# Transformer blocks and the feed-forward, router and query stage behind them, run as one stage

## What was changed

The two stages become one, `core_phase`, with one set of tensors, semaphores and PSUM banks; there is no end of a stage between them. The large tensors of the blocks lie in the memory of `left` and `right`, and several buffers of the mixing part are reused. The second norm of the last block (the items from `LAST` on) is not turned back to columns: VectorE applies its gain from rows of the vector (`lns`), and adds the result to `h` in place, while the bias was added to `h` by GpSimd at the start of the stage. Steps 16 and 17 are replaced by a written-out order, in which the first two chunks of the feed-forward and router stand between the last item's products; these products use two banks of the ring, and the other two hold `pH` and `pL`. The router's decision is computed once for all chunks. The query projection alternates between two pairs of banks, each chunk has its own buffer of parts, and the stage ends without waiting for the last two chunks' stores. The operands of sequence 1 are loaded before the attention begins; the semaphores of the merged stage are cleared at the start of the attention stage.

```diff
+LAST = ITEMS - NC
+FULL_STEPS = STEPS_BEFORE + NC * LOOPS
 def steps(eng, body):
     for s in range(STEPS_BEFORE):
@@ -272,15 +276,67 @@
     with eng.Fori(0, LOOPS) as l:
         for s in range(STEPS_BEFORE, STEPS_BEFORE + NC):
             body(s, l)
-    for s in range(STEPS_BEFORE + NC * LOOPS, ITEMS + 2):
+    for s in range(FULL_STEPS, ITEMS):
         body(s, 0)
...
+        left_f, right_f = words(g["left"]), words(g["right"])
+        w1 = grid(left_f[:, 0:KD * FF], KD)
+        H = grid(left_f[:, 2048:2048 + KF * CH], KF)
+        w2 = grid(left_f[:, 6144:6144 + KF * D], KF)
+        mix = grid(right_f[:, 0:KD * CH], KD)
+        a1 = grid(right_f[:, 1024:1024 + KD * CH], KD)
+        X1T = grid(right_f[:, 2048:2048 + KD * T], KD)
+        s1 = grid(right_f[:, 6144:6144 + KD * CH], KD)
+        s2 = grid(right_f[:, 7168:7168 + KD * CH], KD)
...
+        early_parts = mixing[:, 4096:7168].bitcast(BF16).rearrange("p (i s k t) -> p i s k t", i=2, s=SPLIT, k=KD)
+        part = [early_parts[:, 0], early_parts[:, 1], g["parts"][:, 0], g["parts"][:, 1]]
...
+        pH = ring[0]
+        pL = ring[1][:, 0:NT * EXPERTS0].rearrange("p (t e) -> p t e", e=EXPERTS0)
+        pF = ring[1][:, 256:257]
+        pQ = [[pN[:, 2 * k:2 * k + 2, :].rearrange("p a b -> p (a b)") for k in range(KD)], [ring[0][:, :], ring[1][:, :]]]
+        pE = [ring[2], ring[3]]
...
+        def into_h(s):
+            return s - 2 >= LAST
...
+        def late_bank(r):
+            return ring[2 + r % 2]
...
             def stored(c):
                 sp.wait_ge(s_p3, c + 1)
                 for s in range(CH // SEQ):
                     sp.dma_start(g["qparts"][c * CH // SEQ + s].rearrange("i k p t -> p (i k) t"),
-                                 part[:, c % 2, :, :, s * SEQ:(s + 1) * SEQ].rearrange("p i k t -> p (i k) t")).then_inc(s_st[c % 2], 16)
+                                 part[c][:, :, :, s * SEQ:(s + 1) * SEQ].rearrange("p i k t -> p (i k) t")).then_inc(s_st[c], 16)
             stored(0)
+            sp.wait_ge(s_full, PRODUCTS)
+            sp.wait_ge(s_s2, ITEMS)
+            sp.wait_ge(s_n, 2 * ITEMS)
             sp.wait_ge(s_st[0], 16 * CH // SEQ)
             operands_loaded(sp, g, 0)
-            for c in range(1, NC):
+            stored(1)
+            operands_loaded(sp, g, 1)
+            for c in range(2, NC):
                 stored(c)
-            for i in range(2):
-                sp.wait_ge(s_st[i], 16 * CH // SEQ * NC // 2)
...
+            sp.wait_ge(s_st[1], 16 * CH // SEQ)
...
+                if ln2(s) and not into_h(s):
+                    pe.wait_ge(s_xn2, NC * l + s - 1)
+                    pe.wait_ge(s_x1, s + NC * l)
+                    to_columns(pe, pR, xn[1], ident).then_inc(s_r2, 1)
...
+            def late_product(r, n_k, lhsT, rhs, ready=None):
+                bank = late_bank(r)
+                pe.wait_ge(s_free, r + (1 if r < END + 2 else 3))
+                for k in range(n_k):
+                    if ready:
+                        ready(k)
+                    last = pe.matmul(bank[:, :], lhsT(k), rhs(k), start=(k == 0), stop=(k == n_k - 1))
+                last.then_inc(s_full, 1)
+            def late_w1(f):
+                late_product(END + f, KD, lambda k: w1[:, k, f * P:(f + 1) * P], lambda k: X1T[:, k, (NC - 1) * CH:NC * CH])
+            def late_w2(m):
+                late_product(END + KF + m, KF, lambda k: w2[:, k, m * P:(m + 1) * P], lambda k: H[:, k, :],
+                             None if m else lambda k: pe.wait_ge(s_h, KF * (ITEMS - 1) + k + 1))
...
+            def hidden(c):
+                pe.wait_ge(s_fx, c + 1)
                 if c:
-            def hidden(c):
-                pe.wait_ge(s_x, c + 1)
-                if c == 0:
-                    pe.wait_ge(s_w, 48)
-                if c:
-                    pe.wait_ge(s_sq, c)
+                    pe.wait_ge(s_fre, c)
+                else:
+                    pe.wait_ge(s_fw, 48)
+                    pe.wait_ge(s_free, RING + END)
...
+            n = norms_before(ITEMS)
+            pe.wait_ge(s_s1, ITEMS)
+            to_rows(s1, n)
+            xf_transposed(0, 0)
+            hidden(0)
+            logits(0)
+            pe.wait_ge(s_xn1, ITEMS)
+            to_columns(pe, pR, xn[0], ident).then_inc(s_r1, 1)
+            pe.wait_ge(s_s2, ITEMS - 1)
+            to_rows(s2, n + 1)
+            pe.wait_ge(s_x1, ITEMS)
+            for f in range(KF // 2):
+                late_w1(f)
+            down(0, n + 2)
+            for f in range(KF // 2, KF):
+                late_w1(f)
+            xf_transposed(0, 1)
+            late_w2(0)
+            hidden(1)
+            logits(1)
+            late_w2(1)
+            pe.wait_ge(s_s2, ITEMS)
+            pe.wait_ge(s_fha, 1)
+            to_rows(s2, n + 2)
+            down(1, n + 3)
+            xf_transposed(0, 2)
+            hidden(2)
+            logits(2)
+            down(2, n + 3)
+            xf_transposed(0, 3)
+            hidden(3)
+            logits(3)
+            down(3, n + 3)
...
+                if c >= 2:
+                    pe.wait_ge(s_qr1, c - 1)
                 for k in range(KD):
-                    last = pe.matmul(pQ[k], wq[:, 0, k, :], xT[:, c % 2, k, :], start=True, stop=True)
+                    last = pe.matmul(pQ[c % 2][k], wq[:, 0, k, :], xT[:, c % 2, k, :], start=True, stop=True)
                 last.then_inc(s_q, 1)
...
+            columns_copied(0)
+            hidden_relu(0)
+            x1_copied(ITEMS - 1, NC - 1)
+            for f in range(KF):
+                h_made(ITEMS - 1, f, late_full(END + f))
+                if 1 <= f <= TPC:
+                    xf_row(0, 1, f - 1)
+            columns_copied(1)
+            f_made(ITEMS - 1, 0, late_full(END + KF))
+            hidden_relu(1)
+            rows_normalised(0, 2)
+            f_made(ITEMS - 1, 1, late_full(END + KF + 1))
+            gaps_raised(0)
+            columns_copied(2)
+            hidden_relu(2)
+            rows_normalised(0, 3)
+            columns_copied(3)
+            hidden_relu(3)
+            gaps_raised(1)
...
             for c in range(NC):
                 act.wait_ge(s_q, c + 1)
-                if c >= 2:
-                    act.wait_ge(s_st[c % 2], 16 * CH // SEQ * (c // 2))
                 for k in range(KD):
-                    last = act.activation(part[:, c % 2, 0, k, :], pQ[k], ACT.Copy)
+                    last = act.activation(part[c][:, 0, k, :], pQ[c % 2][k], ACT.Copy)
                 last.then_inc(s_p1, 1)
                 if c + 1 < NC:
                     query_columns_copied(c + 1)
-                act.wait_ge(s_r1, c + 1)
-                act.activation(part[:, c % 2, 1, :, :], rest[:, :, :], ACT.Copy).then_inc(s_p2, 1)
+                act.wait_ge(s_qr1, c + 1)
+                act.activation(part[c][:, 1, :, :], rest, ACT.Copy).then_inc(s_p2, 1)
...
+            pool.wait_ge(s_ln, 32)
+            for c in range(NC):
+                hc = h[:, c * TPC:(c + 1) * TPC, :]
+                pool.tensor_tensor(hc, hc, lnb[:, :].unsqueeze(1).to_broadcast([P, TPC, D]), ALU.add).then_inc(s_lb, 1)
...
+            with pool.Fori(0, LAST) as i:
+                for j in range(2):
+                    block_rstd(2 * i + j + 1)
+                tables_prepared(i)
+            block_rstd(2 * LAST + 1)
+            for i in range(LAST, ITEMS):
+                tables_prepared(i)
+            slots_prepared(g["xe"][SLOTS:SLOTS + CAP, :], CAP)
+            for c in range(NC):
+                for n in range(2 * (LAST + c) + 2, min(2 * (LAST + c) + 3, 2 * ITEMS) + 1):
+                    block_rstd(n)
+                front_rstd(0, c)
+            for c in range(NC):
+                front_rstd(1, c)
...
+            def gained(c):
+                for j in range(TPC):
+                    last = dve.scalar_tensor_tensor(xn[1][:, j, :], pN[:, j, :], mv[:, j, 0:1], lns[:, :], ALU.subtract, ALU.mult)
+                last.then_inc(s_xn2, 1)
+                dve.wait_ge(s_xn2, LAST + c + 1)
+                dve.sem_inc(s_nf, 1)
+            def into_rows(c, n):
+                dve.wait_ge(s_rs, n)
+                dve.wait_ge(s_lb, c + 1)
+                for j in range(TPC):
+                    t = c * TPC + j
+                    last = dve.scalar_tensor_tensor(h[:, t, :], xn[1][:, j, :], rstd[:, j:j + 1], h[:, t, :], ALU.mult, ALU.add)
+                last.then_inc(s_fhb, 1)
+                dve.wait_ge(s_fhb, c + 1)
+                counted(0, c)
+                aggregate(0, c)
...
+            link = Chain(dve, s_dve, chain_at(ITEMS, 0)).link
+            n = norms_before(ITEMS)
+            first_sum(ITEMS, 0)
+            first_norm(ITEMS, 0, link, n + 1)
+            second_sum(ITEMS, 0)
+            squared(0)
+            ranked(0)
+            second_norm(ITEMS, 0, link, n + 2)
+            into_rows(2, n + 2)
+            rows_added(0)
+            counted(1, 0)
+            squared(1)
+            ranked(1)
```

(204 more changed lines are left out.)

929 lines of the change are left out of this document (384 added, 545 removed).

## The program it belongs to

```python
def reference(x, ...):
    h = embed(x)                                   # [8, 256, 256]
    h = h + blocks(_layernorm(h))
    h = h + ffn0(_layernorm(h))
    h = h + attention1(_layernorm(h))              # q = x per head @ Wq, used as query, key and value
    h = h + experts1(_layernorm(h))

def blocks(x):
    for i in range(4):
        residual = x
        q, k, v = (x @ W[i] + b[i] for W, b in ((Wq, bq), (Wk, bk), (Wv, bv)))
        Q, K = elu(q) + 1.0, elu(k) + 1.0
        KV = sum(K * v, axis=1); Ksum = sum(K, axis=1)
        V = Q * KV / (Q * Ksum + 1e-06)
        a = gelu(gelu(V @ Wo[i] + bo[i]))
        x = _ln(a + residual, ln1_s[i], ln1_b[i])
        residual = x
        h = gelu(x @ W1[i] + b1[i])                # 256 -> 1024
        f = gelu(h @ W2[i] + b2[i])                # 1024 -> 256
        x = _ln(f + residual, ln2_s[i], ln2_b[i])
    return x

def ffn0(x):
    out_shared = square(relu(x @ Ws1)) @ Ws2
    prob = trunc(softmax of the top 2 of x @ Wr)   # 8 experts; nonzero only where a weight is 1
    return out_shared + experts weighted by prob
```

## Where the time went without the edit

| what | value |
|---|---|
| device time, median of 3 runs | 1364.64 us (1362.53 to 1365.74) |
| span of the profiled execution, which is its own time in the profile | 1361.2 us, 15556 instructions |
| TensorE matmul busy | 1145.9 us (84%) |
| TensorE weight loads busy | 634.1 us (47%) |
| VectorE busy | 688.7 us (51%) |
| ScalarE busy | 602.7 us (44%) |
| GpSimd busy | 302.8 us (22%) |
| mean granted TensorE clock | 0.920 |

### Its profile

How to read it: one execution, slowest core, us unless ns; L and a number is a source line. 1 busy time by engine, 2 the same in 40 slices (tenths; PEclk the granted TensorE clock), 3 DMA queues, 4 the chain that set the end, 5 groups by cost and what they waited for, 6 DMA issues and landing times. The chain is left out here.

```text
span 1361.2 us, 15556 instructions
## 1 busy us (share of the span) xinstructions
PE 1145.9 (84%) x4506; PEld 634.1 (47%) x4506; DVE 688.7 (51%) x1935; ACT 602.7 (44%) x995; POOL 302.8 (22%) x314
## 2 busy tenths in 40 slices
PE   5649999999999999999999885665987877868872
PEld 4424444444444444444444433441554445446661
DVE  2245645664556455644564513636878854522221
ACT  3335554555455544554455222351674553014431
POOL 5000100000000000000000001107001765427774
PEclk9769999999999999999999896885998878889996
DMA  3200110221012200112011102055743216138997
GB/s 92 95 0 0 43 66 8 74 74 42 4 61 81 73 19 23 66 50 96 9 43 43 43 0 79 1 116 116 123 71 62 102 54 208 63 113 170 181 232 125
DMA packets 56755, 99.57 MB, mean 73 GB/s; under 512 B 10327, under 2 KB 37555, under 8 KB 56440
## 3 DMA queue, kind: packets, MB, share of 16 engines
q1 hardware_dynamic: 37544, 55.94, 15.4%
q0 software_dynamic: 19152, 42.92, 12.2%
HBM read 55.33 MB, written 53.00 MB: 80 GB/s over the span
## 5 line engine op out<-in xcount | busy, mean ns | idle before, releaser
L418 PE MATMUL b_ring<-b_H,b_w 128*128 128x512 f32 x512 | 224.8, 592 | 0.0
L418 PE MATMUL b_ring<-b_X1T,b_w 128*128 128x512 f32 x512 | 223.5, 595 | 0.0
L612 POOL TENSOR_TENSOR b_rstd<-b_veps,b_mhalf 128x4 f32<-128x4 f32 x32 | 32.6, 1019 | 707.0 <-DVE b_veps L69 707.0
L418 PE MATMUL b_ring<-XT,b_wqkv 128*128 128x512 f32 x384 | 174.8, 599 | 7.0 <-DMA b_wqkv<-in_wqkv 7.0
L418 PEld LDWEIGHTS b_ring<-b_X1T,b_w 128*128 128x128 f32 x512 | 96.5, 191 | 116.3 <-issue 109.5
L418 PEld LDWEIGHTS b_ring<-b_H,b_w 128*128 128x128 f32 x512 | 96.1, 190 | 115.2 <-issue 115.2
L568 ACT ACTIVATE b_H<-b_ring,b_cur 128x512 f32<-128x512 f32 x128 | 88.0, 687 | 76.9 <-PE b_ring L418 69.8
L418 PEld LDWEIGHTS b_ring<-XT,b_wqkv 128*128 128x128 f32 x384 | 71.5, 193 | 85.8 <-issue 78.1
L669 DVE RECIPROCAL b_rec<-b_den 128x1024 f32<-128x1024 f32 x16 | 104.9, 6553 | 0.6
L1773 DVE TENSOR_REDUCE a_nmax<-a_pA 128x2 f32<-128x512 f32 x128 | 84.8, 687 | 31.7 <-PE a_pA L1469 29.6
L543 ACT ACTIVATE b_ffo<-b_ring,b_cur 128x512 f32<-128x512 f32 x32 | 22.0, 687 | 170.1 <-PE b_ring L418 170.1
(11 more groups left out here) (309 smaller groups left out, 1799.9 us busy)
## 6 DMA issues: line engine op xcount, KB each, us to landing
xe<-b_nil POOLq DMA_DIRECT2D x16, 1284.0 KB, 5.3
x_rows<-xe SPq DMA_DIRECT2D x32, 321.0 KB, 3.9
b_w<-in_w SPq DMA_DIRECT2D x8, 1024.0 KB, 5.2
x_wt<-in_wexp SPq DMA_DIRECT2D x16, 384.0 KB, 4.4
b_wqkv<-in_wqkv SPq DMA_DIRECT2D x4, 768.0 KB, 4.6
qparts<-f_part SPq DMA_DIRECT2D x8, 384.0 KB, 5.0
right<-qparts SPq DMA_DIRECT2D x16, 192.0 KB, 4.8
left<-qparts SPq DMA_DIRECT2D x16, 192.0 KB, 5.1
```

What stands on the lines that cost most here:

```text
L418: last = pe.matmul(bank[:, :], lhsT(k), rhs(k), start=(k == 0), stop=(k == n_k - 1))
L612: pool.tensor_tensor(rstd[:, :], veps[:, :], mhalf[:, :], ALU.pow).then_inc(s_rs, 1)
```

## Timing with the edit

Faster: a run takes 2.8% less time than it did.

| what | before | after |
|---|---|---|
| device time, median | 1364.83 us (1362.53 to 1365.74, 4 runs) | 1325.38 us (1323.88 to 1327.17, 4 runs) |
| ratio, 95% interval | | 0.9715 [0.9701, 0.9729] |
| span of the profiled execution | 1361.2 us | 1325.5 us |
| TensorE matmul busy | 1145.9 us (84%) | 1137.3 us (86%) |
| VectorE busy | 688.7 us | 687.0 us |

What follows compares the result with a forecast made beforehand. TensorE bounds the blocks; from their last steps on, a four-engine chain sets the time. Attention 41 us earlier, less 1.5 for clearing semaphores, gives 1364.6 - 39.5 = 1325 us, range 1316 to 1336 us.

Steps and rivals of the forecast that it cites:

- main statement: From the blocks' last steps on, a chain across TensorE, ScalarE, VectorE and GpSimd sets the time, not the products.
- an attention 39.5 us earlier: Attention's first product: 41 us less than 925.46, of which clearing semaphores may take 1.5; 39.5 us is the whole forecast gain.
- Flag at 841 us: Routing flag: last products end about 6 us later, at 816 us, then 25 us of remaining work; flag 35 us earlier.
- From the flag to the attention: End of the merged stage: flag at about 841 us, stage end at about 884, with ScalarE's 8.26 us store wait gone.
- the 1.5 us for clearing semaphores: At the start of attention, clearing all semaphores may take 1.5 us of the 41 us gained.
- SyncE sets the end at 884 us: End of the merged stage: SyncE issues one more set of operands ahead of the last stores, setting the end there.
- Later stages only start earlier: Stages from the attention on should only start earlier; no further gain or loss was counted.
- The way to the other side, the woven products at half the clock: Woven products' 14.96 + 13.90 us double without a full ring, in-order waits return 14 us: 1368 us; slower 0.02.

## Looking back

### Why the prediction came true, and where its steps missed

The prediction was 1325 us, between 1316 and 1336, and 1325.4 us was measured. Its main statement held: a chain across four engines behind the last items, not the products, is what the change shortens. Two of its steps missed. That the number came out within 1 us is partly luck: two errors cancelled ahead of the flag, and of the sum, an attention 39.5 us earlier, 38.1 us were measured.

**The main cause.** The gain comes from taking waits out of the stretch between the last norm of the blocks and the routing flag, which comes 36.7 us earlier (876.46 to 839.76 us). The largest share is the last norm that stays in rows. Undone from the changed kernel step by step, the runs gave:

| kernel | flag, us | median, us | ratio to two stages |
|---|---|---|---|
| changed | 839.8 | 1325.4 | 0.9715 |
| without the weave between the products | 843.3 | 1331.3 | 0.9752 |
| and feed-forward only behind the last norm | 853.6 | 1340.1 | 0.9811 |
| and last norm back through columns, ScalarE's calls in the old order | 868.5 | 1356.4 | 0.9949 |
| two stages | 876.5 | 1364.8 | 1 |

Each flag is from one execution; three kernels with the same program up to the flag had it at 839.8, 841.1 and 841.4 us, so a difference of two flags is uncertain by about 1.6 us. The steps were undone in this one order, and in another their shares could differ.

So the weave is worth 3.5 us of the flag, starting the first chunks beside the last norm 10.3 us, the norm in rows 14.9 us, and merging the stages by itself 8.0 us. The shares of the kernel's time are 0.4, 0.6, 1.4 and 0.5%, with intervals of 0.2 to 0.3 each way. The 14.9 us are two sets of transposes with their waits for ScalarE and VectorE ahead of chunk 0 (21.0 us from the last product to the feed-forward's first transposes against 10.8), and four chunks in 40.2 instead of 34.7 us, less 0.8 us by which the last product ended earlier with columns. Of the 8.0 us for merging, 5.3 are the idle time of TensorE at the change of stage (6.86 us ahead of the transposes to rows with two stages, 1.54 with one; the prediction read all 6.86 as the change of stage, but the rest is a wait for ScalarE's copy), and 2.5 are an earlier end of the last product, whose cause no run shows. In the merged kernel through columns the four chunks take as long as with two stages (40.2 and 40.4 us), so deciding the routing once instead of per chunk brought nothing that shows.

**Flag at 841 us: right by two errors.** The prediction had the weave shift the end of the last product by 6 us, to 816, and 25 us behind it. Measured were 811.6 and 28.2 us. Chunk 0's work went into the 6.14 us in which TensorE idled before, and without the weave the products ended at 808.1 us, so it shifts them by 3.5 us. Behind them TensorE waits another 3.80 us for the norm's bank ahead of the second product of chunk 1 (VectorE reads the bank until 818.36 us, the product starts at 818.52); the prediction does not name this wait.

**From the flag to the attention: this step failed.** The prediction had 43 us for it (841 to 884, ahead of the 1.5 us for clearing semaphores), 6 us less than the 49.0 with two stages, and counted the end of ScalarE's wait of 8.3 us for a store towards that. The wait fell to 1.13 us, but the attention began 47.6 us behind the flag, 1.4 us less than before, and in the three kernels of the table between changed and two stages, which have the same end of the stage, 49.0 to 49.7 us. So the new end of the stage brought nothing that shows. With two buffers of parts in the changed kernel ScalarE waited 7.53 us again and the kernel's ratio was the same, 0.9715.

**SyncE sets the end at 884 us: right mechanism, too small.** The attention began at 887.4 us, 0.5 us behind SyncE's last issue. The four last stores were issued from 881.4 us on and took SyncE 5.42 us, 3.42 of it for the last one, so that they end at 886.9. With the twelve loads ahead of them moved behind, the attention started at 880.7 us and the kernel took 1318.95 us. No run shows the 1.5 us for clearing the semaphores: between SyncE's last issue and the attention there are only 0.52 us.

**Later stages only start earlier: right within 2.5 us.** The attention started 38.1 us earlier, its last output transposes were copied 37.1 us earlier (1134.75 and 1097.64 us), and the spans differ by 35.7 us; the medians differ by 39.5.

**The way to the other side, the woven products at half the clock: it did not come.** A stretch after:

```profile
770.00:812.00 42.00, 39.91 (x141) 21.44 (x138) 16.80 (x60) 15.73 (x26) 3.48 (x5) 1.00 0.00 0
```

Columns: stretch, its length, busy time of TensorE, weight loads, VectorE, ScalarE and GpSimd, then granted clock, DMA share and GB/s. The stretch runs from chunk 0's first product to the end of the last item's. With two banks instead of four and 39.91 of 42 us busy the granted clock stayed at 1.00, that is 2.4 GHz; without the weave it was 0.92 in the same stretch.

### What to carry to other kernels

- Where two stages meet, count the times that the data changes layout and engine between the last product of one and the first of the next; each costs a wait even where the work itself is 1 or 2 us. Keeping the norm in the layout that the next stage reads was worth 14.9 us of the flag, the weaving of products 3.5.
- Put independent chunks beside a chain's tail (10.3 us of the flag here), and keep each engine's list in the order in which others wait for it: two calls of ScalarE in the other order cost 14.6 us of the flag and 12.5 us of the medians.
- Before counting a wait that a change removes, ask which engine is last at the end of the stage. Here it was SyncE with a list of transfers. As long as that list was longer, the removed wait gave nothing that shows; moving twelve transfers that nobody needed yet brought the attention 8.3 us closer to the flag. What the removed wait gives once the list is short was not tried.

### What was unexpected in the hardware

Idle stretches around the stage cost twice, as the clock falls with them. Stretches of the kernel before, of the merged kernel with the last norm through columns and ScalarE's calls in the old order, and of the same kernel with ScalarE's scaling of the next chunk ahead of its copy for this one (columns: stretch, its length, busy time of TensorE, weight loads, VectorE, ScalarE and GpSimd, then granted clock, DMA share and GB/s):

```profile
776.00:810.00 34.00, 33.14 (x88) 16.59 (x88) 4.41 (x16) 9.30 (x14) 1.03 (x1) 0.91 0.11 42
810.00:837.00 27.00, 7.88 (x37) 6.48 (x38) 11.65 (x38) 3.98 (x7) 5.80 (x11) 0.55 0.29 100
```

```profile
807.00:827.00 20.00, 7.21 (x33) 5.56 (x32) 10.84 (x33) 2.99 (x5) 2.47 (x4) 0.63 0.00 0
827.00:866.00 39.00, 31.72 (x157) 24.11 (x158) 19.79 (x71) 15.52 (x30) 4.41 (x9) 0.84 0.00 1
```

```profile
827.00:883.00 56.00, 41.32 (x162) 31.04 (x162) 22.22 (x77) 15.39 (x30) 4.39 (x9) 0.68 0.00 0
```

Where TensorE was busy for 8 of 27 us the mean granted clock was 0.55, and the four hidden products behind such a stretch took 3.78 us, against 1.98 at full clock. With the scaling ahead of the copy TensorE waited 4.26 us ahead of chunk 1 and 5.76 us ahead of chunk 2, the hidden products behind these waits took 3.78 and 3.54 us, and the stretch had 0.68. The Trainium skill, "TensorE: Matmul & The Clock Gate", Part 1: The HAM clock gate, has two states only, 1.2 GHz after idling and 2.4 GHz after sustained work; these traces agree: in the kernel with ScalarE's old order the granted clock was 0.50 from 831.4 to 835.0 us, where the four products took 3.78 us, and 1.00 from 842.0 to 844.0 us, where they took 1.98.

One issue can hold SyncE for microseconds. The median store of the early parts took 0.48 us to issue; of the four stores behind the twelve loads in the changed kernel, the last took far longer (timeline of SyncE):

```profile
883.44 3.42 SPq L576 DMA_DIRECT2D qparts<-parts  x1
```

With the twelve loads moved away the longest of these stores still took 2.33 us. In both kernels the DMA engines were busy throughout (DMA share 1.09 from 874 to 887 us, and 1.12 from 874.3 to 880.6 us in the other). Whether that is what holds the issue was not tried.
